# Two score bank pairs, an attention in another order, and layer ends listed batch by batch, in a four-layer network

### What is the reference?

```python
def recurrent(x, state, ...):                 # layers 0 and 2
    xa = ln(x); sx = shifted(xa) - xa
    r, k, v, g, w = five projections of xa + sx * (mix + tanh(...) @ maa_w2)
    for t in tokens:                          # 32 heads of 8 x 8
        a = k_t[..., :, None] * v_t[..., None, :]
        out = einsum('bhi,bhij->bhj', r_t, u * a + s)
        s = a + w_t[..., :, None] * s
    x1 = x + (group_norm(out) * g) @ Wo.T
    xc = ln(x1); xk2, xr2 = xc + sx2 * maa_k, xc + sx2 * maa_r
    return x1 + sigmoid(xr2 @ Wfr.T) * (square(relu(xk2 @ Wfk.T)) @ Wfv.T)

def first_attention(ctx, x, mask, ...):       # layer 1: 512 keys, then an MLP
    h = concat([ctx, x]); q, k, v = x @ q_w + q_b, ...   # 16 heads of 16
    attn = softmax(where(mask, q k^T / 16, -inf))
    y = rmsnorm((attn @ v) @ out_w + out_b + x)
    return gelu(y @ w1 + b1) @ w2 + b2 + x

def second_attention(x, ctx, mask, ...):      # layer 3: 256 keys
    a = ln(ctx); q, k, v = x @ Wq.T, a @ Wk.T, a @ Wv.T
    attn = softmax(where(mask, q k^T / 4, -inf))
    return x + tanh(gate) * ((attn @ v) @ Wo.T)
```

### What was edited?

The query scores of steps 1 and 2 go to banks 2, 3 and 0, 1 in turn (`score_banks`; banks 0 and 1 hold the scores by keys from step 3 on). A block then waits for the maximum two blocks back. In the second attention the probabilities times values stand between the first and the second block of a step, q and k of the next batch are projected in one step, the values of batches 1, 2 and 3 are projected in steps 2, 3 and 6 rather than ahead of the steps, the stack has 8 slots in place of 6, and the last batch is normalised and projected group by group, accumulating in banks 2 and 3. At both layer ends the lists name batches `two` and `three` singly, with one stage cut in two; the wait for the last batch's x moves from ahead of step 0 to step 1. The mask is loaded earlier in the first layer, and GpSimd turns it into rows at the start of each recurrent layer. ScalarE loads the square root's table once more, and the first attention's q and k are projected chunk by chunk.

```diff
-SLOTS = 6
+STACK_SLOTS = (6, 8)
-PV_AT = ((1, 3), (1,))
+PV_AT = ({1: (0, 1), 3: (2, 3)}, {0: (0, 1)})
-PE_END = (["last"] + ["first"] + ["last"] + ["first"] + ["last"] + ["begin"] + ["last"] * 7 + ["begin"] * 2 +
-    ["last"] * 2 + ["begin"] + ["last"] * 2 + ["begin"] + ["last"] * 4)
+PE_END = ("two three first two three first two three three two three two begin three two begin two three begin begin "
+          "three two two two three three three",
+          "two three first two three first two three two three two three begin two three two begin begin three begin "
+          "two two two three three three begin")
...
         def early_v(at):
-            return range(0 if at == 0 else BATCH)
+            return range(at)
...
             if i == 0:
-                return [("q", b + 1, g)] if more and g < 2 else []
-            rows = {0: [(old >= 0, ("sum", old)), (more, ("k", b + 1, 0, 0))],
-                    1: [(old >= 0, ("den", old, 0)), (old >= 0, ("den", old, 1)), (more, ("k", b + 1, 1, 0))],
+                return []
+            tail = {15: [("sum", 2)], 16: [("den", 2, 0), ("den", 2, 1)], 17: [("o", 2, 0, 0), ("o", 2, 0, 1)],
+                    18: [("o", 2, 1, 0), ("o", 2, 1, 1)]}
+            last = [("dg", k - ATT_STEPS)] if 0 <= k - ATT_STEPS < GROUPS else []
+            if k >= ATT_STEPS:
+                return tail.get(k, []) + last
+            rows = {0: [(old >= 0, ("sum", old)), (more, ("q", b + 1, 0)), (more, ("k", b + 1, 0, 0))],
+                    1: [(old >= 0, ("den", old, 0)), (old >= 0, ("den", old, 1)), (more, ("q", b + 1, 1)),
+                        (more, ("k", b + 1, 1, 0))],
...
+            values = {2: 1, 3: 2, 6: 3}
+            late = [("v", values[k], 0, t) for t in range(2) if k in values]
+            return [piece for due, piece in rows[g] if due] + late + tail.get(k, [])
...
+        def score_banks(k, u):
+
+            return 0 if k in (1, 2) and u % 2 == 1 else 2
...
+            sp.wait_ge(s.aug_int, 1)
+            for row in (48, 112):
+                sp.dma_start(mask_view(0)[row:row + 1, :], d["mask0"]).then_inc(s.ld_mask, 16)
...
-                run(PE_END, first=first, last=last, begin=begin)
+                run(PE_END[ly], first=first, two=finish(ly, 2, True), three=finish(ly, 3, True), begin=begin)
...
-                pe.wait_ge(s.x_out, BATCH * (at + 1))
...
-                        U = unit(at, G, u)
-                        if U >= 1:
-                            pe.wait_ge(s.max_ready, U)
+                        U, B = unit(at, G, u), score_banks(k, u)
+                        read = U - 1 if k in (1, 2) and (k, u) != (1, 0) else U
+                        if read >= 1:
+                            pe.wait_ge(s.max_ready, read)
...
+                    def spread_group(g1):
+
+                        pe.wait_ge(s.o_kept, G0 + GROUPS * (BATCH - 1) + g1 + 1)
+                        bank = use("dg", g1)
+                        mm(PS[:, bank, 0:SEQ], K("den_pick"), O[:, (BATCH - 1) % 2, g1], start=True, stop=True)\
+                            .then_inc(s.ring_ready, 1)
+
+                    def output_group(g1):
+
+                        if g1 == 0:
+                            pe.wait_ge(s.max_ready, unit(1, ATT_STEPS, 0))
+                        pe.wait_ge(s.last_on, g1 + 1)
+                        for c in range(CH):
+                            last = mm(PS[:, 2 + c, 0:SEQ], A("o", g1, DIM, c * P, P), O[:, (BATCH - 1) % 2, g1],
+                                      start=g1 == 0, stop=g1 == GROUPS - 1)
+                            if g1 == GROUPS - 1:
+                                last.then_inc(s.last_out, 1)
...
+                    if k == 1:
+                        pe.wait_ge(s.x_out, BATCH * (at + 1))
...
-                        if i in PV_AT[at]:
-                            probs_times_v(k - 4, i - 1)
-                            probs_times_v(k - 4, i)
-                        for name, *which in pieces(at, k, i):
+                        if due and due[0][0] == "m":
+                            maxima_to_rows(due.pop(0)[1])
+                        for kt in PV_AT[at].get(i, ()):
+                            probs_times_v(k - 4, kt)
+                        for name, *which in due:
                             piece[name](*which)
...
+                def normalise_group(g1):
+
+                    o = O[:, (BATCH - 1) % 2, g1]
+                    bank, free = ready("dg", g1)
...
+                    v.reciprocal(rden[:, :], PS[:, bank, 0:SEQ]).then_inc(free, 1)
+                    wait_read(dve, at, "dg", g1)
+                    v.tensor_tensor(o, o, rden[:, :], ALU.mult).then_inc(s.last_on, 1)
...
+                pool.wait_ge(s.ld_mask, 32 * (ly + 1))
+                gp.tensor_scalar(mask_floats, mask_view(ly), 0, -MASKED, ALU.is_equal, ALU.mult).then_inc(s.aug_ready, 1)
```

More of the change, by code:

```diff
@@ L119 @@
 DVE_FINISH = (0, 1, 4, 4, 5, 7, 7, 7, 8, 10, 11, 11, 11, 12, 13, 15)
-PE_END = (["last"] + ["first"] + ["last"] + ["first"] + ["last"] + ["begin"] + ["last"] * 7 + ["begin"] * 2 +
-    ["last"] * 2 + ["begin"] + ["last"] * 2 + ["begin"] + ["last"] * 4)
-DVE_END = (["last"] * 2 + ["first"] * 2 + ["last"] * 11 + ["begin"] + ["last"] * 3 + ["begin"] + ["last"] * 2)
-ACT_END = (["first"] * 12 + ["last"] * 4 + ["begin"] * 2 + ["last"] * 4 + ["begin"] + ["last"] * 4)
+PE_END = ("two three first two three first two three two three two begin three two begin two three begin begin "
+          "three two two two three three three",
+          "two three first two three first two three two three two three begin two three two begin begin three begin "
+          "two two two three three three begin")
+DVE_END = ("two three first two three two three two first three two three two two three two three two three three two three",
+           "two three first two three two three first two three two three two two three two three two three three two three "
+           "begin")
+ACT_END = ("two three two three two begin two three begin three two begin three two two begin three three",
+           "two three two three two three two three begin two begin begin three two two begin three three")
+ACT_FIRST = 12
 VCOLS = len(RWKV_VECS) * CH
@@ L176, in build @@
             split = sb("split", [P, CH, 2, HT + SEQ], F32R, stack=st)
-            stacks = sb("stacks", [P, SLOTS * PAIRS * (HT + SEQ)], F32R, stack=st)
+            stacks = sb("stacks", [P, STACK_SLOTS[0] * PAIRS * (HT + SEQ)], F32R, stack=st)
             O = sb("O", [P, 2, GROUPS, SEQ], stack=st)
@@ L274, in run @@
         def run(order, **stages):
-            for name in order:
+            for name in order.split():
                 next(stages[name])
@@ L322, in fill @@
             more, late = inside and b + 1 < BATCH, inside and b not in early_v(at)
-            if k == STEPS - 1:
+            if at == 0 and k == STEPS - 1:
                 return {0: [("den", old, 0)], 1: [("den", old, 1)]}.get(i, [])
@@ L359, in build @@
         for at in range(2):
-            first = [("q", 0, 0), ("q", 0, 1), ("k", 0, 0), ("k", 0, 1)]
+            first = [("q", 0, 0), ("k", 0, 0), ("q", 0, 1), ("k", 0, 1)]
             first += [("v", b, i) for b in early_v(at) for i in range(keys(at) // SEQ)]
@@ L369, in build @@
                             ends += [piece[:3]]
-                after = {STEPS - 2: [("sum", BATCH - 1)], STEPS - 1: [("o", BATCH - 1, 0), ("o", BATCH - 1, 1)]}.get(k, [])
+                after = []
                 if at == 0:
+                    after += {STEPS - 2: [("sum", BATCH - 1)], STEPS - 1: [("o", BATCH - 1, 0), ("o", BATCH - 1, 1)]}.get(k, [])
                     after += {YMS_STEP: [("yms", 0)], YRS_STEP: [("yrs", 0)],
@@ L516, in _ @@
                     sp.dma_start(wa[:, 0:A3WCOLS], d["wa1"]).then_inc(s.ld_wa1, 16)
-                    load_mask(1)
+                    sp.wait_ge(s.aug_int, 2)
+                    for row in (48, 112):
+                        sp.dma_start(mask_view(1)[row:row + 1, :], d["mask1"]).then_inc(s.ld_mask, 16)
                 sp.wait_ge(s.y_ready, PLANES * (at + 1))
@@ L555, in _ @@
                     sp.dma_start(wr[:, wcut[2]:], d["w1"][:, wcut[2]:]).then_inc(s.ld_w1c, 16)
[L556 to L559, removed]
+            wait_read(sp, 1, "o", 2, 1)
+            store(sp, 2)
+            for c in range(CH):
+                n = CH * (HALVES - 1) + c
+                sp.wait_ge(s.last_kept, c + 1)
+                sp.dma_start(d["out"][:, n, SEQ:HT], X[:, n, SEQ:HT]).then_inc(s.out_done, 16)
+            sp.wait_ge(s.out_done, 16 * (BATCH + 1))
         @block.tensor
@@ L778, in rwkv @@
                 second = projections(ly, 1)
-                first, last = in_turn(finish(ly, 0), finish(ly, 1)), in_turn(finish(ly, 2), finish(ly, 3))
+                first = in_turn(finish(ly, 0, False), finish(ly, 1, False))
                 recurrence(ly, 0, second, PE_PROJECT)
@@ L841, in attention @@
                     project_q(0, c)
```

(54 more changed lines are left out.)

110 lines of the change are left out of this document (58 added, 52 removed).

### What does the profiler show before the change?

The page is one execution under the profiler, slowest core; times in us unless marked ns, Lnnn a source line. Parts: engine busy times, 40 slices in busy tenths (PEclk is TensorE's granted clock), DMA queues, the critical chain, the costliest instruction groups (busy, mean ns, idle before and its releaser), DMA issues.

```text
span 750.8 us, 9372 instructions
## 1 busy us (share of the span) xinstructions
PE 629.2 (84%) x3688; PEld 390.0 (52%) x3688; DVE 460.6 (61%) x585; ACT 292.3 (39%) x427; POOL 214.4 (29%) x247
## 2 busy tenths in 40 slices
PE   5798897688769899888798997988976989778776
PEld 2344445456535556454566773444454667445444
DVE  3527869966555676767234448088799656546653
ACT  2322141132515766547436433412312343466450
POOL 1142844330112222211124326038453210222000
PEclk9899998989788999999889999999988899889999
DMA  9500000000765655530000031000000013556600
GB/s 333 242 1 0 1 0 1 1 0 5 190 136 132 184 129 129 128 65 3 1 1 1 0 121 62 0 1 0 1 1 0 1 39 92 131 138 164 142 17 29
DMA packets 15970, 49.23 MB, mean 66 GB/s; under 512 B 2556, under 2 KB 7294, under 8 KB 13344
## 3 DMA queue, kind: packets, MB, share of 16 engines
q1 hardware_dynamic: 15928, 48.65, 24.0%
HBM read 31.47 MB, written 16.96 MB: 65 GB/s over the span
## 4 chain that ended last, share of the span: by engine, by line
PE 59%; DVE 32%; issue 3%; ACT 3%; DMA 2%; SPq 0%; POOL 0%; DVEq 0%; ACTq 0%
DVE mx L1342 6%; PE PS L713 6%; PE PS L916 5%; PE PS L568 5%; PE PS L569 5%; PE PS L930 4%; DVE PS L1152 4%; PE PS L872 3%; PE PS L834 3%; PE PS L630 3%; PE PS L897 3%; PE PS L824 2%; DVE xaP L1167 2%; DVE xm L1122 2%; DVE sx L1167 2%
## 5 line engine op out<-in xcount | busy, mean ns | idle before, releaser
L1342 DVE TENSOR_REDUCE mx<-PS 128x2 f32<-128x1024 f32 (+1 forms) x96 | 117.3, 1222 | 68.3 <-PE PS L872 42.1
L1628 ACT ACTIVATE probs<-PS 128x1024 f32<-128x1024 f32 x96 | 98.3, 1024 | 85.5 <-PE PS L897 85.1
L916 PE MATMUL PS<-probs,vp 128*32 128x256 f32 x768 | 54.9, 407 | 0.0
L687 PE MATMUL PS<-vhi,sel 128*128 128x512 f32 x64 | 37.8, 590 | 17.9 <-DVE xc L1167 5.2
L1763 POOL TENSOR_TENSOR xm<-xm,xaP 128x1024 f32<-128x1024 f32 x20 | 44.2, 2227 | 26.5 <-DVE xm L1122 26.5
L1833 POOL CAST mxs<-mx 128x8 fp32r<-128x8 f32 x32 | 6.2, 193 | 158.2 <-DVE mx L1342 158.2
L1152 DVE TENSOR_TENSOR PS<-PS,kS 128x512 f32<-128x512 f32 x64 | 43.5, 686 | 8.8 <-PE PS L690 8.7
L897 PE MATMUL PS<-stacks 51*128 51x256 f32 x384 | 42.1, 299 | 7.0 <-ACT probs L1628 6.5
L872 PE MATMUL PS<-stacks 49*128 49x512 f32 x128 | 33.5, 519 | 16.1 <-DVE mx L1342 15.6
L1771 POOL TENSOR_TENSOR sq<-sq,rr 128x512 f32<-128x512 f32 x16 | 20.4, 1276 | 79.9 <-DVE sq L1167 79.9
L897 PEld LDWEIGHTS PS<-stacks 51*128 51x128 f32 x384 | 35.5, 199 | 13.7 <-ACT probs L1628 9.4
(11 more groups left out here) (199 smaller groups left out, 1357.5 us busy)
## 6 DMA issues: line engine op xcount, KB each, us to landing
stacks<-planes SPq DMA_DIRECT2D x16, 576.0 KB
planes<-split SPq DMA_DIRECT2D x8, 768.0 KB, 3.8
stacks<-planes SPq DMA_DIRECT2D x16, 384.0 KB
planes<-split SPq DMA_DIRECT2D x8, 512.0 KB, 2.9
wa<-in_wa SPq DMA_DIRECT2D x1, 3328.0 KB, 21.7
wr<-in_w SPq DMA_DIRECT2D x3, 1024.0 KB, 6.3
planes<-split SPq DMA_DIRECT2D x24, 128.0 KB, 2.8
planes<-split SPq DMA_DIRECT2D x8, 256.0 KB, 3.9
```

The lines of the kernel that those rows point to most:

```text
L687: mm(PS[:, bank, :], R("spread", j), vhi[:, n], start=True, stop=False)
L916: last = mm(PS[32 * h:32 * h + 32, 4, (G % 2) * SEQ:(G % 2 + 1) * SEQ], vp[:, place, block + kt, head * VW:head * VW + 32], probs[:, G % 2 ...
L1342: v.tensor_reduce(out, got, AX_X, ALU.max).then_inc(s.max_ready, 1)
L1628: a(probs[:, G % 2, kk, t].rearrange("p e i q -> p e (i q)"), PS[:, 0:2, :], ACT.Exp)\
```

### How fast was the old version?

| | before |
|---|---|
| time, median of 3 | 754.26 us (751.49 to 756.28) |
| profiled execution, time | 752.92 us |
| profiled execution, span | 750.8 us |
| granted TensorE clock, mean | 0.932 |
| TensorE matmul busy | 629.2 us (84%) |
| VectorE busy | 460.6 us (61%) |
| ScalarE busy | 292.3 us (39%) |
| GpSimd busy | 214.4 us (29%) |
| first maximum of the first attention starts | 213.5 us |
| last maximum of the second attention starts | 723.7 us |

### What happened to the run time?

Run time went down by 3.2%.

The changed kernel takes 730.64 us, the median of 4 runs (727.68 to 731.81); the kernel before took 754.63 us in the same comparison. The ratio is 0.9681, with a 95% interval from 0.9638 to 0.9724: 24 us, 3.2% less.

What follows compares the result with a forecast made beforehand. Bound by maximum and matmuls taking turns on one bank pair in score steps, elsewhere by TensorE full or waiting on a dependent chain. Savings 3 + 1.5 + 2.5 + 6 + 5 + 10 = 28 us, less 3, gave 729 us, between 717 and 743.

Steps and rivals of the forecast that it cites:

- the order at the layer ends: Both layer ends: batches two and three finished apart, one's elementwise work under the other's 13.63 us of projections; 3 us saved each.
- the second bank pair: Attention steps 1 and 2: next scores no longer wait for the maximum before; 3 us saved in first attention, 1.5 in second.
- The way to the other side: Layer ends: TensorE waits for the wrong batch, both 8 us longer; transfers eat the steps' gain, clock lower; about 757 us.
- Moving the value projections of three batches out of the layer end: Layer ends: three of four batches leave a 3.65 us stretch, reappearing in steps 2, 3 and 6; about 2.5 us saved.
- Probabilities times values between the two score blocks of a step: Second attention: this 1.00 us moves into the wait for the first maximum; eight steps from step 8, 5 us saved.
- those transfers and the mask rows: Faster steps run into the stack transfer, and GpSimd builds mask rows ahead of the second layer's mixing; 3 us taken off.
- The end of the program: Tail: last batch's end shrinks by about 8 us, third batch's earlier output gives 2 more; 10 us saved.

### Why was the prediction right, and which of its steps were not?

The prediction was 729 us, within 717 and 743, and the time was 730.64 us. The whole is right, and its nearness to the middle is in part luck. Two terms are off by more than the uncertainty of the runs, the order at the layer ends (6 us forecast, 16 measured) and the second bank pair (4.5 forecast, none measured), and the terms do not add as the prediction added them. The way to the other side that it named, layer ends made longer by a TensorE that waits for the wrong batch, did not come: the first layer end got 12.9 us shorter.

**The main cause of the 24 us is the order in which TensorE, VectorE and ScalarE take the last two batches at the two layer ends.** The prediction had this mechanism, the elementwise work of one batch under the projections of the other, and put 3 us on each end. With the old order alone put back the kernel took 745.08 us, 16 us more (give or take 5); in its trace 7.9 us of that are in the first layer end and 6.3 us in the third layer and the layer end behind it. So the term is the one most mis-sized. In the first layer end it counted neither all the idle time nor the clock. From 163 us to the start of the last 48 projection instructions TensorE was idle for 8.9 us before, 3.83 of them in one pause right ahead of them, and 2.6 us after, 0.91 of them there. The 48 instructions ran at a granted clock of 0.78, between its two levels of 1.2 and 2.4 GHz, in 13.63 us before, and at 1.00, all at 2.4 GHz, in 10.64 us after. The Trainium skill, "TensorE: Matmul & The Clock Gate", section "HAM oscillation — how this bites in real kernels", tells that waits between bunches of matmuls make the next bunch start at the lower clock; these two traces agree, with 0.78 against 1.00.

The second layer end gained 8.4 us, but not by the clock: there TensorE paused for only 0.71 us before, value projections filled the gap, and the 48 instructions took 10.6 us at 1.00 both before and after. From the recurrence's last sums to the first maximum TensorE had 41.3 us of matmuls before and 35.1 after, so 6.1 of the 8.4 us are work that was moved out, and 2.3 idle time. With the old lists put back, and the value projections still moved out, the 48 instructions ran at 0.80 behind a pause of 2.67 us and the layer end took 45.6 us (47.9 before, 39.5 after): there the order and the moved projections work together. So the 16 us are what the order is worth beside the rest of the change, and not its share of the 24.

**Two bank pairs for the scores of steps 1 and 2 brought nothing that could be measured.** The prediction gave them 4.5 us, half a microsecond for each of ten turns. With one pair alone put back the kernel took 728.22 us, 2 us less (give or take 4). The step that failed is that the turns of these steps are on the path. In the first attention TensorE's waits for the maximum did fall by 3.6 us (14.1 to 10.5), and the stretch from the first to the last maximum was not shorter for it (139.6 us against 137.9 with one pair). In the second attention the scores of these steps end 2.9 us earlier, but step 3 needs the next stack unit, which follows from the last batch's x through two transfers (6.71 and 8.31 us in the first attention), and the wait for it grew from 0.30 to 1.98 us. The Trainium skill, "Perfetto Trace Analysis", section "Matmuls", advises to rotate independent groups of matmuls through different banks so that emptying one overlaps with filling the next. The overlap came; the time did not.

**Moving the value projections of three batches out of the layer end** was put at 2.5 us. With all four batches ahead of the steps again the kernel took 732.29 us, 4 us more (give or take 4), 5.2 us later at the first maximum and 2.2 us shorter in the steps. The prediction read the 3.65 us group as all of the four batches' values; 16 instructions are two batches, and all 32 take 7.07 us. The three batches that moved are 5.3 us by that figure, twice what was counted, and 2 us came back in the steps.

**Probabilities times values between the two score blocks of a step** were put at 5 us, eight steps with up to 1 us each. With the old place alone put back the kernel took 737.11 us, 8 us more (give or take 5), so the direction is right and the size may be. How it comes about is only in part shown. In one execution of each, TensorE's waits in the steps add to 16.2 us with the old place and to 13.3 us with the new; the larger part of the difference is a granted clock of 0.85 against 0.96 with much the same instructions, and whether the order causes that is open. Yet the steps as a whole did not get shorter (82.0 us before, 83.5 after). What the order gave was spent on the value projections (2.2 us of steps) and on transfers: TensorE's waits for the stack rose from 4.0 to 10.2 us, and with half the stack units' transfers left out the steps took 4.4 us less and the kernel 722.91 us, 5 us less (give or take 4).

**For those transfers and the mask rows** the prediction took 3 us off. Both are there. GpSimd's 3.65 us of mask rows at the start of the third layer push its other work under two VectorE instructions, which then take 5.12 us in place of 3.20; TensorE waits 1.9 us longer for them and runs its next matmuls 1.3 us longer, at a granted clock of 0.71 in place of 0.81. That is 3.2 us in the traces, for the mask rows alone; the transfers come on top, so the term was too small. Against it stand 2.0 and 1.4 us of VectorE's work that left the two layer ends; what they gave there was not measured.

**The end of the program** was put at 10 us, 8 from the last batch's finish and 2 from the third batch's earlier output. In all, the stretch behind the last maximum lost 6.1 us, 27.1 to 21.0. The chain from the last probabilities times values to the last write did shrink by 7.1 us, from 12.2 to 5.1. But the prediction missed that the group-wise work moves in front: with the old finish alone put back the last probabilities times values ended 2.7 us sooner after the last maximum, so that the finish was worth 3.6 us in that execution; over all executions of that kernel it was 9 us, give or take 6. The other 2.5 us were still gained with the old finish back, which is about the 2 us put on the third batch.

The parts, each taken back alone, add to 35 us (16, -2, 4, 8 and 9), more than the 24 us of the whole. They are not independent: in the traces the old order at the layer ends also lengthened the second attention's steps by 3.3 us, and the old place of probabilities times values the stretch behind the steps by 5.0 us. GpSimd makes the mask rows at the new place in every one of these kernels, so none of them gives back the 3.2 us. What stays open are 5.0 us of the first layer end, which came with the later wait for the last x, the finer first projections and the mask rows built elsewhere; these were not tried apart.

### What carries over to other kernels?

Where several engines run fixed lists, look for the stretch in which the engine with the most work is half empty just before a block of it that nobody can help with: giving the streams to it one after the other, rather than in lockstep, was worth 16 us (give or take 5) beside the rest of a change that gave 24, though the busy times hardly changed. Price such a gap with the granted clock of the block behind it, not with its length alone, and look first whether other work already fills it, as in the second layer end. When work is moved to an engine with time to spare, look at what it pushes back there: 3.65 us on GpSimd cost TensorE 3.2 us. And before a buffer is doubled, follow the chain one stage further: a turn that ends sooner gains nothing if the next stage waits for a transfer that started from something else.

### What was not expected of the hardware?

The same 48 projection instructions took 13.63 us at a granted clock of 0.78, 12.70 us at 0.83 and 10.64 us at 1.00. Whole stretches moved with it too: most of the second attention's steps had 70.2 us of matmul time at a clock of 0.85 in one kernel and 64.3 us at 0.96 in another, with about the same instructions. Yet a lower clock did not always mean longer steps: with the old finish of the last batch put back they took 82.7 us at 0.92, against 83.5 us at 0.96.

A VectorE instruction with two operands of 128x512 floats took 0.74 us when GpSimd was idle and about 2.6 us while GpSimd added 128x1024 floats to others, in the same place of the third layer before and after.
